# An fp8 attention stage on VectorE: the next batch's input work redistributed over the steps and moved within a step

## The edit

`prepare` is called in front of the early tile's `head_squares` and no longer at the end of the step. The steps of its parts change: gathers and adds have a list of steps, the two moments, the shift, the turn and the scaling lie in other steps, and the rounding is cut in two, `clip_z` (two instructions) and `round_z` (three) one step later. The stage starts five steps earlier (-20 for -15). The instructions themselves stay the same.

```diff
-    HPB, NSQ, NRAW, NHR, NCB, PRE, FIRST = BANK // HD1, 2, 3, 4, 5, 8, -15
+    HPB, NSQ, NRAW, NHR, NCB, PRE, FIRST = BANK // HD1, 2, 3, 4, 5, 8, -20
...
-    GATHERED, ADDED, MOMENTS, SECOND, SHIFTED, TURNED, SCALED, CLIPPED = -23, -20, -14, -13, -12, -11, -10, -9
+    GATHERED, ADDED = [-28, -27, -26, -25, -24, -23], [-23, -22, -22, -21, -21, -20]
+    MOMENTS, SECOND, SHIFTED, TURNED, SCALED, CLIPPED, ROUNDED = -16, -15, -13, -12, -11, -10, -9
...
             if self.on(u - 2):
                 self.sums(v, u - 2)
+            self.prepare(v, w)
             for x in self.early(w):
                 self.head_squares(v, x)
             next(rounding, None)
             for x in late:
                 self.scale_heads(v, x)
             next(rounding, None)
-            self.prepare(v, w)
...
         for j in range(TOP_K):
-            b = self.batch(w, self.ADDED + j)
+            b = self.batch(w, self.ADDED[j])
             if b is not None:
                 self.combine.add(v, self.rows, b, j)
         b = self.batch(w, self.CLIPPED)
+        if b is not None:
+            self.clip_z(v, b)
+        b = self.batch(w, self.ROUNDED)
         if b is not None:
             self.round_z(v, b)
...
-    def round_z(self, v, b):
-        c = self.k.dve
-        zb, zm, zs = (x.rearrange("p j c t -> p (j c t)") for x in (self.zc[:, b % 2], self.zm[:, :, :, :], self.zs[:, :, :, :]))
+    def of_z(self, b):
+        return [x.rearrange("p j c t -> p (j c t)") for x in (self.zc[:, b % 2], self.zm[:, :, :, :], self.zs[:, :, :, :])]
+
+    def clip_z(self, v, b):
+        c, (zb, zm, _) = self.k.dve, self.of_z(b)
         c.after(self.z_scaled)
         c.mark(v.tensor_scalar(zb, zb, -FP8_MAX, None, ALU.max))
         c.after()
-        c.mark(v.tensor_scalar(zm.bitcast(U16), zb.bitcast(U16), 0x7F80, None, ALU.bitwise_and))
-        c.after()
+        self.z_clipped = c.mark(v.tensor_scalar(zm.bitcast(U16), zb.bitcast(U16), 0x7F80, None, ALU.bitwise_and))
+
+    def round_z(self, v, b):
+        c, (zb, zm, zs) = self.k.dve, self.of_z(b)
+        c.after(self.z_clipped)
         c.mark(v.tensor_scalar(zm, zm, 2.0 ** -6, self.GRID, ALU.max, ALU.mult))
...
             for j in range(TOP_K):
-                b = self.batch(w, self.GATHERED + j)
+                b = self.batch(w, self.GATHERED[j])
                 if b is not None:
                     self.combine.gather(g, self.rows, b, j)
```

## What the kernel has to compute

```python
x = x + _L0_ffn_ref(_layernorm(x), ...)          # top 6 of 32 experts, weighted sum of 6 rows per token
x = x + _L1_xattn_ref(_layernorm(x), ctx_2048, ...)

def _div_clamp_fp8(x, scale):
    y = jnp.clip(x / scale, -448.0, 448.0).astype(jnp.bfloat16).astype(jnp.float32)
    return _fp8_roundtrip(y)

def _L1_xattn_ref(hidden_states, cond, ...):     # 16 heads of 128, 8 groups
    ln_out = _ln(hidden_states, ln_w, ln_b)
    q  = _ln(linear(_div_clamp_fp8(ln_out, q_in_scale), wq), qln_w, qln_b)     # per head
    k  = _ln(linear(_div_clamp_fp8(ln_out, k_in_scale), wk), kln_w, kln_b)
    v  = linear(_div_clamp_fp8(ln_out, v_in_scale), wv)
    core = _gqa(q, k, v)                          # softmax(q k^T / sqrt(d)) v
    qx = _ln(linear(_div_clamp_fp8(ln_out, qx_in_scale), wqx), qxln_w, qxln_b)
    kx, vx = split(cond @ w_kv_x.T); kx = _ln(kx, kxln_w, kxln_b)
    xout = _gqa(qx, kx, vx)
    cat = concat([core, xout])
    return (_div_clamp_fp8(cat, proj_smooth) @ wproj.T) * (proj_in_scale * proj_w_scale)
```

## Baseline

| what | us |
|---|---|
| median of three runs | 2248.9 (2239.39 to 2255.82) |
| the profiled execution, its own time | 2266.52 |
| span of its trace | 2264.7 |
| TensorE matmul busy in the span | 1916.5 (85%) |
| VectorE busy | 1714.2 (76%) |
| ScalarE busy | 1370.8 (61%) |
| GpSimd busy | 1004.7 (44%) |

### One profiled run, no edit

One profiled execution on the slowest core, in us unless ns is written; L12 is line 12 of the kernel. 1 busy time (PEld: TensorE's weight loads), 2 busy tenths in 40 slices (PEclk: granted clock), 3 DMA queues, 4 the chain that ended last, 5 costly groups with the idle time before them and its releaser, 6 DMA issues. The chain is left out here.

```text
span 2264.7 us, 41312 instructions
## 1 busy us (share of the span) xinstructions
PE 1916.5 (85%) x12949; PEld 1186.2 (52%) x12949; DVE 1714.2 (76%) x4078; ACT 1370.8 (61%) x3527; POOL 1004.7 (44%) x1285
## 2 busy tenths in 40 slices
PE   6999889999679999999999998599378666888888
PEld 3444355666356666666666666466144234333334
DVE  4899758465578989989989888566687676888855
ACT  0777621343168888888888787233166665577743
POOL 4444200443375666655566543432774343343210
PEclk7999869999899999999999999699599878799979
DMA  5677420688230000000010000542798311677610
GB/s 148 149 182 180 126 91 1 204 245 260 71 62 19 17 20 22 20 20 22 17 20 20 12 4 4 207 146 71 198 249 226 109 38 26 147 190 187 148 35 38
DMA packets 258373, 223.66 MB, mean 99 GB/s; under 512 B 36607, under 2 KB 237970, under 8 KB 257906
## 3 DMA queue, kind: packets, MB, share of 16 engines
q1 hardware_dynamic: 234866, 179.26, 29.2%
q0 software_dynamic: 12240, 32.39, 5.6%
q10 hardware_dynamic: 11056, 9.38, 1.3%
HBM read 142.50 MB, written 79.32 MB: 98 GB/s over the span
## 5 line engine op out<-in xcount | busy, mean ns | idle before, releaser
L3603 POOL TENSOR_TENSOR f_hr<-f_hr,half_pow 128x4 f32<-128x4 f32 x192 | 214.0, 1115 | 159.3 <-DVE f_hr L3423 157.7
L966 ACT ACTIVATE a_PT<-bank 128x512 f32<-128x512 f32 x384 | 214.0, 603 | 87.3 <-PE bank L720 80.6
L852 DVE TENSOR_REDUCE a_nm<-bank 128x2 f32<-128x512 f32 x384 | 242.8, 684 | 26.2 <-PE bank L713 22.2
L3516 ACT ACTIVATE f_Pm<-bank,f_nmax 128x128 f32<-128x128 f32 x512 | 182.1, 378 | 95.7 <-DVE f_nmax L3438 95.4
L713 PE MATMUL bank<-a_stack_k,a_stack_q 57*128 57x256 bf16 (+1 forms) x768 | 164.0, 298 | 84.9 <-DVE a_nm L852 46.6
L3304 PE MATMUL bank<-f_cut_w,f_zc 128*128 128x512 f16 x768 | 201.2, 386 | 13.9 <-DVE f_raw L3433 7.6
L3597 POOL TENSOR_TENSOR f_Pm<-f_Pm,f_rs 128x512 f32<-128x512 f32 x128 | 137.5, 1074 | 150.3 <-DVE f_rs L3443 150.3
L3423 DVE TENSOR_REDUCE f_hr<-f_sq 128x4 f32<-128x516 f32 x192 | 132.2, 689 | 84.7 <-ACT f_sq L3551 83.7
L966 ACT ACTIVATE f_cut_w<-bank 128x512 f32<-128x512 f32 x256 | 141.6, 600 | 51.1 <-PE bank L720 41.4
L852 DVE TENSOR_REDUCE spare<-bank 128x2 f32<-128x512 f32 x256 | 162.2, 681 | 7.7 <-PE bank L713 6.3
L720 PE MATMUL bank<-a_stack_q,a_stack_k 60*128 60x256 bf16 (+1 forms) x768 | 157.5, 290 | 4.3 <-ACT a_PT L966 4.1
(11 more groups left out here) (419 smaller groups left out, 4948.9 us busy)
## 6 DMA issues: line engine op xcount, KB each, us to landing
o<-a_sums SPq DMA_DIRECT2D x32, 512.0 KB
cut<-a_parts SPq DMA_DIRECT2D x64, 192.0 KB
cut<-a_parts SPq DMA_DIRECT2D x96, 128.0 KB
m_w<-in_w SPq DMA_DIRECT2D x32, 368.0 KB
moe_out<-m_oe ACTq DMA_DIRECT2D x32, 256.0 KB
cut<-spare SPq DMA_DIRECT2D x32, 192.0 KB, 3.5
cut<-spare SPq DMA_DIRECT2D x48, 128.0 KB, 2.7
spare<-cut SPq DMA_DIRECT2D x32, 192.0 KB, 3.6
```

The lines of the kernel that those rows point to most:

```text
L852: v.tensor_reduce(self.nm[:, g % 2, :, at % self.J, at // self.J], self.k.bank[h % 3][:, :].rearrange("p (n m) -> p n m", n=2), AX.X, ALU. ...
L966: a.activation(self.PT[:, h % 8, :, :].rearrange("p m n -> p (m n)"), self.k.bank[3 + h % 3][:, :], ACT.Exp).then_inc(self.a_exp.sem, 1)
L3516: x = a.activation(self.Pm[:, i, j * P:(j + 1) * P], ps[:, j * P:(j + 1) * P], ACT.Exp, bias=self.nmax[:, i, j:j + 1], accum_out=self.rs[: ...
L3603: g.tensor_tensor(f, f, self.k.half_pow[:, 0:self.HPB], ALU.pow).then_inc(self.g_hr.sem, 1)
```

## Measured

The edit saved 1.0% of the run time.

| | kernel before | changed kernel |
|---|---|---|
| median of 15 runs, us | 2251.4 (2239.4 to 2269.8) | 2230.5 (2215.4 to 2237.8) |
| ratio, 95% interval | | 0.9897 (0.9872 to 0.9923) |
| span of the profiled execution, us | 2264.7 | 2223.3 |
| first to last maximum of the fp8 attention, us | 751.0 | 718.8 |
| one typical batch, at a granted clock of 1.00, us | 48.44 | 46.52 |

The changed kernel is 1.0% faster, 21 us by the medians. In the two traces the attention is 32.2 us shorter between its first and last maximum (644.72 to 1395.72 before, 645.47 to 1364.26 after); the stretch from the experts' last copy to the first maximum is 2.8 us longer (58.0 and 60.8 us). The rest of the 41 us between the spans lies outside the stage: above all the last 255 to 265 us ran at a mean granted clock of 0.91 before and 0.96 after.

What follows compares the result with a forecast made beforehand. The prediction took TensorE as the floor, 45.6 us per batch against 48.44, with 2.1 us won in each of 15 batches: 2248.9 - 31 + 4 for the start = 2222 us, range 2205 to 2246.

Steps and rivals of the forecast that it cites:

- faster by over 1%: Whole program: the predicted case of a gain above 1%, chance 0.6; within 1% had 0.33, slower 0.07.
- The two engines take turns waiting, because the steps are uneven.: Fp8 attention: VectorE waits 4.5 us per batch for squares, TensorE 3.0 us for f_raw; steps of 4.55 and 8.18 us.
- The input work fills the gaps of 0.38 us in front of the early tile's sum.: VectorE's idle 0.38 us in odd steps, up to 0.91 in even ones, takes input work of 0.4 to 2.1 us per step.
- The floor is TensorE, 45.6 us per batch, and three quarters of the way to it, 2.1 us, are won.: Attention batch: TensorE's 44.66 us plus 0.95 for f_PT, 2.8 us below 48.44; 2.1 us of that won.
- 15 batches give 31 us.: Fp8 attention stage: the 2.1 us won per batch, over 15 batches, saves 31 us.
- The start pays back 3 to 4 us, by the five more steps and the gathers.: Before the first batch's powers: five more steps and more second-batch gathers, about 1 us each, cost 3 to 4 us.
- The sum: Whole program: 2248.9 us less 31 for the batches plus 4 for the start gives 2222 us.
- The way to slower: f_raw comes 0.7 us later in each of 64 even steps, which makes 2290 us: Output product: GpSimd's early factors come later, f_raw waits, and late f_raw moves back; program 2290 us, slower given 0.07.

## Looking back

### Why the prediction was right

The measured 2230.5 us lies in the range of 2205 to 2246 us around a forecast of 2222 us, and "faster by over 1%" came out at 1.03%, so near to 1% that the interval (0.8 to 1.3%) doesn't settle it. The cause, stated outright: **the work on the next batch's input was uneven over the eight steps, and spreading it evens out VectorE's steps, so that TensorE and VectorE wait less for each other; on top of that, the same work in front of the early tile's sum fills the waits that VectorE has left.** With the new step numbers alone, and the input work still at the end of the step, a typical batch went from 48.44 to 47.43 us, the attention from its first to its last maximum (the stage) from 751.0 to 729.2 us, and the program had a ratio of 0.9896 (0.9867 to 0.9925). With both changes the batch took 46.52 us and the stage 718.8 us. With the new order alone, at the old step numbers, a batch took 48.62 us at full clock, the stage 759.0 us, and the ratio was 1.0019 (0.9984 to 1.0054).

Point by point:

- *The two engines take turns waiting, because the steps are uneven.* Right, and shown. The steps went from 4.5 to 8.2 us to 5.2 to 6.2 us (forecast: 5.2 to 5.9), TensorE's wait for f_raw over twelve batches from 35.8 to 18.6 us, VectorE's for the squares from 54.6 to 3.1 us. What the forecast didn't have: with the uneven steps the granted clock fell now and then. It fell to half twice in the kernel before, behind waits of 2.55 us for f_raw, five times with the order alone, behind waits of 1.93 us, and in these batches not once in any trace with the new steps.
- *The input work fills the gaps of 0.38 us in front of the early tile's sum.* Right only together with the new steps, where it brings 0.9 us per batch and 10.4 us of the stage in the traces; in the timed runs this share isn't settled. Alone it brought nothing per batch: up to 3.8 us of work stood in front of the sum in one step, and VectorE's busy time rose by 1.9 us while its idle time fell by 1.7 us. Which of the two undid the gain isn't shown. The stage got 8 us longer with it, from the falls of the clock and a first batch that took 3.7 us more.
- *The floor is TensorE, 45.6 us per batch, and three quarters of the way to it, 2.1 us, are won.* The size was right (1.9 us: 48.44 to 46.52), the reason only in part, so the nearness is partly luck. The forecast kept a quarter back because f_raw would still come late, and TensorE did wait 1.55 us per batch for it. But what ends the gain is VectorE: 45.87 us busy of 46.52. The forecast took its busy time of 43.62 us as fixed. It rose by 2.25 us, because instructions that now run beside GpSimd's division are stretched (the second instruction of the LayerNorm's shift from 0.485 to 1.145 us, the first wide sum of the input's rounding from 0.693 to 1.411 us). With the division cut to a sixteenth of its columns (a single run) the busy time was 42.50 us and a batch took 45.25 us, below the 45.6 us that the forecast took for the floor, and TensorE's wait for f_raw fell from 18.6 to 7.0 us in twelve batches.
- *15 batches give 31 us.* Fifteen times 1.92 us are 29 us. The stage is 32.2 us shorter in the traces, of which some 3 us are the two falls of the clock in the kernel before; that the numbers meet so well is luck too.
- *The start pays back 3 to 4 us, by the five more steps and the gathers.* 2.8 us were measured from the experts' last copy to the first maximum (58.0 to 60.8 us), but the reason was wrong: with the new steps alone it is 57.2 us, with the new order alone 61.7 us. It is the order that costs there.
- *The sum*: 2248.9 - 31 + 4 = 2222 us. The stage and the start make -29 us in the traces; the medians say -21 us in the first set of runs and -31 us (2257.2 to 2225.8) in the second.
- *The way to slower: f_raw comes 0.7 us later in each of 64 even steps, which makes 2290 us* (the product is 45 us, so 2294). It shows in the order alone, where TensorE waited 49.5 us for f_raw instead of 35.8 us in twelve batches, though a batch at full clock took no more time for it than before (48.62 us). With the work spread over the steps it didn't come true.

The contention was not in the forecast. SBUF — State Buffer, section "Who interferes with whom", of the Trainium skill says that a VectorE instruction with two SBUF inputs contends with a GpSimd instruction that reads SBUF, that VectorE's two-port modes do so too, and that a reduction never does on this chip. The traces agree: the shift and the sums with two SBUF inputs went to more than 1.1 us beside the division, a 16-bit mask with one input from 427 to 1146 ns (which mode it ran in, no trace shows), and the f32 reduction stayed at 0.65 to 0.69 us when it stood beside the division.

### What to carry to other kernels

Before filling an engine's small waits with side work, spread the work evenly over the steps: here the filling brought 0.9 us per batch with the work spread and nothing with it in lumps. When an engine has lost its idle time, its busy time isn't fixed: look at what the other engine starts at that moment (here GpSimd's division, released by VectorE's own reciprocal), and compare each instruction's mean duration with that of before. Moving such work by one place moved the stretch to the next instruction that was open to it; a shorter division ended most of it. And look at the granted clock batch by batch before putting a longer stage down to the waits: here five falls of the clock for 3.4 us each, against two, made up more than half of a stage's 8 us.

### What the runs showed of the hardware

- A VectorE instruction beside a GpSimd `tensor_tensor` of 128x512 f32 can wait for most of it (the division took 1.03 to 1.2 us in the changed kernel, but for one of 1.3 us): 1.145 us for 0.485, 1.411 for 0.693, 1.146 for 0.427, so 0.66 to 0.72 us more. The reductions and the instructions with PSUM as their source (f_raw 680 ns, the maxima 680 ns) kept their durations in all traces.
- It costs GpSimd little on the mean: the division went from 1074 to 1101 ns. A single one can lose more: with the order alone one took 1.52 us, while VectorE's one-input clip of 128x1024 bf16 beside it kept its 0.42 us.
- Cutting the division from 1.1 us to between 0.23 and 0.39 us took 1.27 us off a batch and 20.1 us off the stage (718.8 to 698.7 us), in a single run.
- TensorE's granted clock fell from 1.00 to 0.50 (2.4 to 1.2 GHz) for 3.4 us right after TensorE had stood idle for 2.55 us (the kernel before, two times) or 1.93 us (the order alone, five of twelve such waits); with the order alone a batch with such a fall lasted 50.27 us for 48.62. With the input work called in front of the reciprocal that starts the division, TensorE stood idle for 1.57 us once per batch, and no fall followed. What decides whether one follows is not shown.
